# Places of the buckets from rows of 64 source nodes in the edge sort of a graph network kernel

## Chip, core and metric

The kernel runs on one core of a Trainium2 chip (trn2). The metric is the device time of one execution in microseconds. The runs of the kernel before took 11377.37, 11384.52 and 11390.43 us, so their median is 11384.52.

## What is computed

A graph has N = 6250 nodes with 32 features and E = 200,000 edges (`src`, `dst`, three pseudo coordinates, one weight). Two residual layers are applied, each to `relu(layernorm(x))`:

```
h = relu(layernorm(x))
x = x + spline_network(h, edges, edge_attr_3)     # three spline convolutions, sums over src
h = relu(layernorm(x))
mi = zeros.at[dst].add(e * h[src]); mo = zeros.at[src].add(e * h[dst])
x = x + four tanh layers of concat(mi, mo, h)
```

The first layer sums over all edges of one source node, the second over both ends. The kernel therefore first sorts the edges, in two orders at once. The rank order goes by source node. The bucket order goes by pairs (block of 256 source nodes, block of 512 destination nodes). The change is in this sort alone.

## The kernel before

**Layout.** The edges lie on 128 partitions with ET = 1568 columns. A column is a tile of 128 edges, and a step takes STEP = 8 columns, so there are STEPS = 196 steps. The upper part of a source number, `hi = src >> 6`, has HI = 98 values (rows of 64 sources), the lower part, `lo`, has 64. The block of a source, `sa = src >> 8`, has NA = 25 values, the block of a destination, `sd`, has ND = 13 and one more for padding (ND1 = 14). So a histogram tile has ROWS = 98 + 25 = 123 rows and COLS = 64 + 14 = 78 columns, and eight tiles fill two banks of PSUM (`acc_s`).

**First stage: count pass (lines 304 to 424).** SP loads the edges and then writes blanks into the DRAM tables and the edge rows. VectorE makes `src_hi16`, `src_lo`, `src_block16` and `dst_block16`, and fp32 copies `src_hi` and `src_block`. `bucket_cells` (L279 to L285) then compares the eight columns of a step with a row of numbers. This gives `hot_row` (98 rows for `hi` and 25 for `sa`) and `hot_col` (64 and 14). `count_up` (L287 to L291) adds `hot_row^T x hot_col` into `acc_s` with eight matmuls. The weights `hot_row[:, half, :, q]` are read at a stride of STEP values. `hot_row` and `hot_col` have two buffers, handed over by `s_hot` and `s_free`.

**Second stage: tables (L451 to L605).** VectorE turns the counts into starts: for each source its first rank and first group, for each bucket its first place (`start_all`, `start_b`). It then does the first layer norm and finds the bucket of each tile (`past_end`). TensorE turns `src_hi` and `src_block` in 24 full and 2 rest transposes (L570), ScalarE copies them to fp16 (L551), and SP writes them to `hi_rows` in DRAM (L592), where a row is one tile. The square root of the norm (L553) comes after these copies on ScalarE. GpSimd sends 64 scatters of group information (`group_info`, L462) and waits for them before the stage ends.

**Third stage: sort (L634 to L771).** For each step SP broadcasts the numbers of the step's 1024 edges to all partitions: `hi_rows_in` (two kinds, L642) and `rows_both` (98 partitions with `hi`, 25 with `sa`, L646). VectorE's `hots` (L666) compares them with the row number of a partition (`hot_turned`, fp32, L670) and with the values of the own edges (`same_hi`, `same_a`, L659), makes the cells again (L282) and masks both with `before` (L664). TensorE counts the step (L289) and gives, for each tile, the running start through `hot_turned` and `start_table` (L744), plus the number of earlier equal edges through `same_hi` (L746) and `same_a` (L748). VectorE's `places` picks the own column (`chosen`, `chosen_b`, L686) and adds up (L692, L693). The results are the rank index `rank_idx` (L699) and the bucket index `bucket_idx` (L700). ScalarE keeps the tables (L721) and stages the edge's row (L726). GpSimd sends eight indirect scatters for a step (`edges_by_rank<-rank_stage,rank_idx`, L765), 1568 in all. Stage and index have DEEP = 4 buffers, given back by `s_sent`. VectorE makes the hots of step k + 1 before the places of step k (L708).

After the sort come the tables of the groups, the three convolutions and the second layer. They follow behind barriers.

## Time and profile before

| what | value |
|---|---|
| runs, median | 11384.52 us (11377.37 to 11390.43) |
| profiled execution: span from first to last instruction | 11351.5 us |
| profiled execution: time of its own | not listed; 33.0 us lie between its span and the median |
| TensorE (PE) busy | 8343.0 us (73%) |
| VectorE (DVE) busy | 7972.5 us (70%) |
| GpSimd (POOL) busy | 6850.3 us (60%) |
| ScalarE (ACT) busy | 4364.6 us (38%) |
| granted TensorE clock, mean | 0.737 of full |

The engines' shares are means over stages that have different limits. The first slices of the page hold the sort: GpSimd is busy at 7 tenths there, VectorE at 5 to 7, TensorE at 5 to 6, with a granted clock of 5 tenths. In a timeline each line has the start, the duration, engine, line, operation and tiles, and in brackets the idle time before it and what ended it. Where neighbouring instructions of VectorE overlap in the records by some 0.08 us, the second was issued before the first had drained.

### The profile page before, as it was taken

Reading aid. Unit: us, or ns where it says so; the run is one execution under the profiler, and the core shown is the slowest. Engines: PE = TensorE matmul, PEld = TensorE weight load, DVE = VectorE, ACT = ScalarE, POOL = GpSimd, SP = SyncE. Lnnn points to the kernel's source line nnn. Section 1 sums busy time; section 2 is a strip of 40 time slices with the busy share of each in tenths; the row PEclk is TensorE's granted clock in tenths of the full one; section 3 lists DMA queues with packets and bytes.
Section 4 is the critical chain, followed back from the end, with each engine's and each line's share of the span. In section 5 each row is a group of like instructions: output and inputs, shape, how many; then the busy total and the mean of one; then the engine's idle time right before and its main releaser. Section 6 shows DMA issues by size and latency. Waiting matters only on the chain. (4 is left out here: it accounts for less than half of the span.)

```text
span 11351.5 us, 410865 instructions
## 1 busy us (share of the span) xinstructions
PE 8343.0 (73%) x149059; PEld 7488.9 (66%) x149060; DVE 7972.5 (70%) x18151; ACT 4364.6 (38%) x11249; POOL 6850.3 (60%) x6842
## 2 busy tenths in 40 slices
PE   6666666666574566565679959898987788888888
PEld 6566655555463555555568847777776688888886
DVE  5577777776574444444458848888887788888887
ACT  0010000000352333333346624444444566666665
POOL 0277777777334777777777717777775334343333
PEclk6555555555555787787789969999999777777777
DMA  1033333332102333333332212222221344444432
GB/s 39 15 75 67 68 68 67 67 68 61 23 9 62 112 111 111 111 115 109 115 103 82 77 29 62 62 62 62 62 62 52 111 127 126 127 126 128 126 129 96
DMA packets 825177, 932.53 MB, mean 82 GB/s; under 512 B 336620, under 2 KB 581924, under 8 KB 824590
## 3 DMA queue, kind: packets, MB, share of 16 engines
q1 hardware_dynamic: 641290, 726.84, 22.9%
q0 software_dynamic: 183808, 204.63, 7.2%
q8 instruction: 50, 0.82, 0.0%
q14 instruction: 29, 0.23, 0.0%
HBM read 610.68 MB, written 134.61 MB: 66 GB/s over the span
## 5 line engine op out<-in xcount | busy, mean ns | idle before, releaser
L765 POOL DMA_INDIRECT edges_by_rank<-rank_stage,rank_idx x1568 | 1821.5, 1162 | 505.2 <-issue 475.8
L1427 POOL DMA_INDIRECT c_near_ranked<-h_rows,c_idx x1568 | 1664.9, 1062 | 477.7 <-issue 477.1
L1552 ACT ACTIVATE c_products<-c_pa 125x512 f32<-125x512 f32 x2368 | 1222.6, 603 | 1794.7 <-PE c_pa L1596 1778.7
L1879 POOL DMA_INDIRECT edges_b<-c_send_rows,c_send_idx x1184 | 1310.1, 1106 | 396.1 <-issue 355.0
L1596 PE MATMUL c_pa<-c_near_apart,c_basis 32*125 32x128 f32 x18944 | 744.9, 294 | 1013.5 <-DVE c_near_apart L1515 911.3
L289 PE MATMUL acc_s<-hot_col,hot_row 128*123 128x78 f16 x3136 | 757.0, 410 | 956.2 <-ACT start_table L721 839.9
L2527 PE MATMUL acc_mi_mo<-msg,hot_e 128*128 128x32 bf16 x11328 | 1364.5, 191 | 115.1 <-DVE hot_e L2406 99.8
L1596 PEld LDWEIGHTS c_pa<-c_near_apart,c_basis 32*125 32x125 f32 x18944 | 638.1, 195 | 1132.2 <-issue 1132.2
L289 PEld LDWEIGHTS acc_s<-hot_col,hot_row 128*123 128x123 f16 x3136 | 718.8, 320 | 990.7 <-issue 853.6
L2527 PE MATMUL acc_mi_mo<-msg_rest,hot_e 128*128 128x32 bf16 x11328 | 1338.0, 182 | 0.0
L2527 PE MATMUL acc_mi_mo<-msg_low,hot_e 128*128 128x32 bf16 x11328 | 1336.9, 182 | 0.0
L1607 PE MATMUL c_py<-c_products,c_weights 125*64 125x128 f32 x18944 | 1212.4, 283 | 0.0
L2527 PEld LDWEIGHTS acc_mi_mo<-msg,hot_e 128*128 128x128 bf16 x11328 | 1058.2, 101 | 229.0 <-issue 151.0
L2475 POOL TENSOR_TENSOR msg<-got,edges 128x256 f32<-128x256 f32 x472 | 347.9, 737 | 1425.3 <-DVE got L2396 1425.3
L1607 PEld LDWEIGHTS c_py<-c_products,c_weights 125*64 125x64 f32 x18944 | 1068.9, 141 | 58.0 <-issue 0.2
L2527 PEld LDWEIGHTS acc_mi_mo<-msg_rest,hot_e 128*128 128x128 bf16 x11328 | 1076.9, 104 | 0.0
L2527 PEld LDWEIGHTS acc_mi_mo<-msg_low,hot_e 128*128 128x128 bf16 x11328 | 1024.7, 100 | 0.0
L1497 DVE STREAM_TRANSPOSE c_near<-c_near_runs 128x2048 f32<-128x2048 f32 x74 | 271.4, 3667 | 1068.0 <-DMA c_near_runs<-near_by_rank,c_near_run_idx 1031.0
L744 PE MATMUL pg_s<-start_table,hot_turned 123*128 123x78 f32 x3136 | 1018.2, 446 | 0.0
L2038 ACT ACTIVATE c_products<-c_pa 125x256 f32<-125x256 f32 x2368 | 710.7, 384 | 799.2 <-PE c_pa L2121 799.2
L2404 DVE TENSOR_SCALAR hot_e<-iota,edges 128x512 bf16<-128x512 f16 x1888 | 772.8, 409 | 201.0 <-PE acc_mi_mo L2527 199.3
L2430 ACT ACTIVATE hot_s<-rows,minus_node 128x1024 bf16<-128x1024 f16 x472 | 542.1, 1148 | 937.4 <-PE pg L2510 928.8
(402 smaller groups left out, 21082.3 us busy)
## 6 DMA issues: line engine op xcount, KB each, us to landing
own_d<-hparts SPq DMA_DIRECT2D x1888, 96.0 KB
rows<-local_rows SPq DMA_DIRECT2D x472, 256.0 KB, 3.9
hi_rows_in<-hi_rows SPq DMA_DIRECT2D x392, 256.0 KB
c_dst_rows_in<-dst_rows SPq DMA_DIRECT2D x148, 512.0 KB
near_by_rank<-c_near_ranked SPq DMA_DIRECT2D x98, 768.0 KB
rows_both<-hi_rows SPq DMA_DIRECT2D x196, 196.0 KB
near_h<-c_near_h SPq DMA_DIRECT2D x74, 512.0 KB
c_near<-near_h SPq DMA_DIRECT2D x148, 256.0 KB, 2.7
```

The source lines that it names most:

```text
L289: last = pe.matmul(acc[0:ROWS, bank, at:at + COLS], hot_row[:, half, :, q], hot_col[:, half, :, q], start=False, stop=True, skip_group_che ...
L744: pe.matmul(pg[:, half, bank, at:at + COLS], turned[0:ROWS, half, q * P:(q + 1) * P], table[0:ROWS, half, bank, at:at + COLS], start=True, ...
L765: pool.indirect_dma_start(g.ranked, bass.IndirectOffsetOnAxis(idx[:, r, q:q + 1], 0), stage[:, r, q, :], None, bounds_check=last_rank, oob ...
L1427: pool.indirect_dma_start(near[:, b, q, :], None, g.h1_rows, bass.IndirectOffsetOnAxis(idx[:, b, q:q + 1], 0), bounds_check=last_node, oob ...
L1552: last = act.activation(by_round[:, half, r, rnd], pa[0:K3, r, 0:TR * P].rearrange("p (f e) -> p f e", f=width), ACT.Copy)
L1596: last = pe.matmul(pa[0:K3, r, 0:TR * P].rearrange("p (f j s) -> p f j s", j=TR, s=2)[:, :, j, :], basis[at, q // HALF, q % HALF, :], apar ...
L1607: last = pe.matmul(py[n * width:(n + 1) * width, 0:P], weights[:, f, :], outer[:, half, f, :], start=(f < KP), stop=(f >= width - KP))
L1879: pool.indirect_dma_start(g.edges_b, bass.IndirectOffsetOnAxis(sending.idx[:, n, q:q + 1], 0), sending.rows[:, n, q, :], None, bounds_chec ...
L2038: last = act.activation(by_round[:, half, r, rnd], pa[0:K3, r, 0:TR * P].rearrange("p (e f i) -> p e f i", e=REP, f=F)[:, 0], ACT.Copy)
L2404: dve.tensor_scalar(hot_e[:, gr % 2, q, 0:DST_SB], g.iota16[:, :], g.edges[:, ds(t, 1), 1:2].rearrange("p a b -> p (a b)"), None, ALU.is_e ...
L2430: act.activation(hot_s[:, half, j, :], rows[:, half, 0, :], ACT.Square, bias=minus[:, j:j + 1]).then_inc(s_square, 1)
L2527: last = pe.matmul(acc[:, ds(sb0 * (nj * F) + (j * F + col), F)], hot_e[:, b, q, hot0 + j * P:hot0 + (j + 1) * P], part[:, b, q, side * F: ...
```

## The change

The buckets get no rows and no comparisons of their own any more. Each of the 98 rows of 64 sources now also has 14 columns for the destination blocks, and a row's first place in a bucket is computed once: the bucket's start plus the counts of the earlier rows of the same block (`rows_of`, `block_of_row`, `earlier_row`, three small matmuls). The 25 rows for `sa` go, and with them `src_block16`, `rows_both`, `same_a`, `chosen_b`, `tot_b`, `start_b` and one kind of `hi_rows`. `hot_row` is padded with zeros to 128 rows. The row numbers are written to DRAM in the first stage by one transfer straight from `src_hi16`, with the eight tiles of a step innermost, so the transposes and their copies go. `rows`, `same` and `turned` have the tile innermost too, and the mask is expanded once (`before_t`). The 64 scatters of group information are issued by GpSimd at the beginning of the sort and waited for at its end.

```diff
-        g.hi_rows = nc.dram_tensor("hi_rows", (2, ET, P), F16).ap()
+        g.hi_rows = nc.dram_tensor("hi_rows", (STEPS, P, STEP), F16).ap()
...
-    hot_row, hot_col = sb("hot_row", [P, 2, ROWS, STEP], F16), sb("hot_col", [P, 2, COLS, STEP], F16)
+    before_t = sb("before_by_tile", [P, P, STEP], F16)
+    hot_row, hot_col = sb("hot_row", [P, 2, P, STEP], F16), sb("hot_col", [P, 2, COLS, STEP], F16)
...
     def bucket_cells(eng, k, half):
-        for hot, first, n, of in ((hot_row, 0, HI, hi16), (hot_row, HI, NA, sa16), (hot_col, 0, 64, lo),
-                                  (hot_col, 64, ND1, sd16)):
+        for hot, first, n, of in ((hot_row, 0, HI, hi16), (hot_col, 0, 64, lo), (hot_col, 64, ND1, sd16)):
...
-            last = pe.matmul(acc[0:ROWS, bank, at:at + COLS], hot_row[:, half, :, q], hot_col[:, half, :, q],
+            last = pe.matmul(acc[:, bank, at:at + COLS], hot_row[:, half, :, q], hot_col[:, half, :, q],
...
+            sp.wait_ge(s_hi, 1)
+            with nc.allow_non_contiguous_dma(reason="eight tiles of a lane at a time"):
+                sp.dma_start(g.hi_rows.rearrange("s p t -> p s t"),
+                             hi16[:, :].rearrange("p (s t) -> p s t", t=STEP)).then_inc(s_hi_out, 16)
             sp.wait_ge(s_copied, 1)
             sp.wait_ge(s_cells, 1)
             sp.dma_start(g.edge_rows.rearrange("(p t) w -> p t w", p=P), edge[:, :, :]).then_inc(s_edge_out, 16)
...
+            st.add(dve.memset(hot_row[:, :, HI:P, :], 0.0))
...
+            st.add(dve.tensor_copy(before_t[:, :, :], g.before[:, :].unsqueeze(2).to_broadcast([P, P, STEP])))
...
             dve.sem_inc(s_first, 1)
             dve.sem_inc(s_ends, 1)
-            st.add(dve.tensor_scalar(start_b[:, 0, 64:64 + ND], tiles[:, :], float(P), None, ALU.mult))
+            st.add(dve.tensor_scalar(block_start[:, :], tiles[:, :], float(P), None, ALU.mult))
             st.do(dve.tensor_tensor(start_all[:, 0, 0:64], first_e[:, :], beyond[:, :], ALU.add))
+            dve.sem_inc(s_block, 1)
+            dve.wait_ge(s_row_start, 1)
+            st.do(dve.tensor_copy(start_all[:, 0, 64:64 + ND], pg[0:HI, 1, 1, 0:ND]))
...
-            for m in range(2 * NTR):
-                n = min(P, ET - m // 2 * P)
-                act.wait_ge(s_tr, m + 1)
-                if m >= 4:
-                    act.wait_ge(s_out[m % 4], m // 4 * 16)
-                act.activation(rows16[0:n, m % 4, :], ptr[0:n, m % 2, 0:P], ACT.Copy).then_inc(s_tr16, 1)
             act.wait_ge(s_var, 1)
             act.activation(g.std[:, :], g.var[:, :], ACT.Sqrt).then_inc(s_std, 1)
...
+            pe.wait_ge(s_block, 1)
+            pe.matmul(pg[0:HI, 1, 1, 0:ND], block_of_row[:, :], block_start[:, :], start=True, stop=False)
+            pe.matmul(pg[0:HI, 1, 1, 0:ND], earlier_row[:, :], tot_row[:, :], start=False, stop=True).then_inc(s_row_start, 1)
...
+            sp.wait_ge(s_hi_out, 16)
             sp.wait_ge(s_tab, 1)
...
-                    for kind in range(2):
-                        sp.dma_start(rows[:, half, kind, :],
-                                     g.hi_rows[kind:kind + 1, ds(k * STEP, STEP), :].rearrange("o t e -> o (t e)")
-                                     .to_broadcast([P, STEP * P])).then_inc(s_row[half], 16)
-                    for kind, first, n in ((0, 0, HI), (1, HI, NA)):
-                        sp.dma_start(rows_both[first:first + n, half, :],
-                                     g.hi_rows[kind:kind + 1, ds(k * STEP, STEP), :].rearrange("o t e -> o (t e)")
-                                     .to_broadcast([n, STEP * P])).then_inc(s_row[half], 16)
+                    sp.dma_start(rows[:, half, :, :], g.hi_rows[ds(k, 1), :, :].to_broadcast([P, P, STEP])
+                                 ).then_inc(s_row[half], 16)
...
-                dve.tensor_scalar(turned[0:ROWS, half, :], rows_both[0:ROWS, half, :], row_no[0:ROWS, :], None,
+                dve.tensor_scalar(turned[:, half, :, :], rows[0:HI, half, :, :], g.nodecol[0:HI, 0:1], None,
                                   ALU.is_equal).then_inc(s_turned, 1)
-                st.add(alike(same[:, half, :, :], rows[:, half, 0, :], hi16, k))
-                st.add(alike(same_b[:, half, :, :], rows[:, half, 1, :], sa16, k))
+                st.add(dve.tensor_tensor(same[:, half, :, :], rows[:, half, :, :],
+                                         hi16[:, ds(k * STEP, STEP)].unsqueeze(1).to_broadcast([P, P, STEP]),
+                                         ALU.is_equal))
                 bucket_cells(dve, k, half)
                 st.wait()
                 dve.sem_inc(s_row_free, 1)
-                earlier(same[:, half, :, :])
-                st.add(earlier(same_b[:, half, :, :]))
+                st.add(dve.tensor_tensor(same[:, half, :, :], same[:, half, :, :], before_t[:, :, :], ALU.mult))
...
                 for q, (bank, at) in enumerate(cells):
-                    pe.matmul(pg[:, half, bank, at:at + COLS], turned[0:ROWS, half, q * P:(q + 1) * P],
-                              table[0:ROWS, half, bank, at:at + COLS], start=True, stop=False)
-                    pe.matmul(pg[:, half, bank, at:at + 64], same[:, half, q, :], hot_col[:, half, 0:64, q],
-                              start=False, stop=False)
-                    last = pe.matmul(pg[:, half, bank, at + 64:at + COLS], same_b[:, half, q, :],
-                                     hot_col[:, half, 64:COLS, q], start=False, stop=True)
+                    pe.matmul(pg[:, half, bank, at:at + COLS], turned[:, half, :, q],
+                              table[0:HI, half, bank, at:at + COLS], start=True, stop=False)
+                    last = pe.matmul(pg[:, half, bank, at:at + COLS], same[:, half, :, q], hot_col[:, half, :, q],
+                                     start=False, stop=True)
...
         @block.gpsimd
         def _(pool):
             g.open_sent(pool, s_sent)
+            last_group = held(pool, "last_group", NCK * P - 1)
+            for q in range(64):
+                pool.indirect_dma_start(g.group_info, bass.IndirectOffsetOnAxis(first_u[:, q:q + 1], 0),
+                                        info[:, q, :], None, bounds_check=last_group,
+                                        oob_is_err=False).then_inc(s_scat, 16)
```

## Rows read from the trace of the kernel before

**Rows 1.** Windows, the sort: busy time and count of each engine, granted clock.
```profile
560.00:2835.00 2275.00, 1411.31 (x7840) 1378.73 (x7840) 1642.54 (x3525) 214.84 (x585) 1791.88 (x1538) 0.50 0.33 68
```

**Rows 2.** Waits in 600 to 2800 us: total, times, longest.
```profile
POOL edges_by_rank L765 <- issue: 454.2, 1491, 0.3
```

**Rows 3.** Timeline of GpSimd, first and last scatters of the sort.
```profile
574.92 1.19 POOL L765 DMA_INDIRECT edges_by_rank<-rank_stage,rank_idx  x1 [27.82 <-DVEq L702]
...
2853.66 0.97 POOL L765 DMA_INDIRECT edges_by_rank<-rank_stage,rank_idx  x1 [0.30 <-issue]
...
2872.80 0.97 POOL L765 DMA_INDIRECT edges_by_rank<-rank_stage,rank_idx  x1 [0.30 <-issue]
```

**Rows 4.** Timeline of one sort step, GpSimd and VectorE.
```profile
1202.51 1.16 POOL L765 DMA_INDIRECT edges_by_rank<-rank_stage,rank_idx  x1 [0.30 <-issue]
1202.80 0.75 DVE L670 TENSOR_SCALAR hot_turned<-rows_both,row_number 123x1024 f32<-123x1024 f16 x1 [0.40 <-DVE bucket_idx L700]
...
1203.46 1.22 DVE L659 TENSOR_TENSOR same_hi<-hi_rows_in,src_hi 128x1024 f16<-128x1024 f16 x1
1203.98 1.54 POOL L765 DMA_INDIRECT edges_by_rank<-rank_stage,rank_idx  x1 [0.30 <-issue]
1204.60 1.22 DVE L659 TENSOR_TENSOR same_a<-hi_rows_in,src_block 128x1024 f16<-128x1024 f16 x1
```

**Rows 5.** Lines by form, 600 to 2800 us: busy, mean ns, idle before.
```profile
L659 DVE TENSOR_TENSOR same_hi<-hi_rows_in,src_hi 128x1024 f16<-128x1024 f16 x189 | 229.3, 1213 | 0.0
...
L664 DVE TENSOR_TENSOR same_hi<-same_hi,before 128x1024 f16<-128x1024 f16 x189 | 128.6, 680 | 0.0
...
L282 DVE TENSOR_TENSOR hot_row<-src_hi,num_row 128x784 f16<-128x784 f16 x189 | 105.1, 556 | 0.0
L282 DVE TENSOR_TENSOR hot_col<-src_lo,num_row 128x512 f16<-128x512 f16 x189 | 78.3, 414 | 0.0
...
L282 DVE TENSOR_TENSOR hot_row<-src_block,num_row 128x200 f16<-128x200 f16 x189 | 47.6, 252 | 0.0
...
L282 DVE TENSOR_TENSOR hot_col<-dst_block,num_row 128x112 f16<-128x112 f16 x189 | 38.8, 205 | 0.0
```

**Rows 6.** Timeline of the count pass, the first comparison of two following steps.
```profile
427.82 0.57 DVE L282 TENSOR_TENSOR hot_row<-src_hi,num_row 128x784 f16<-128x784 f16 x1 [0.59 <-PE acc_s L289]
...
429.62 0.57 DVE L282 TENSOR_TENSOR hot_row<-src_hi,num_row 128x784 f16<-128x784 f16 x1 [0.60 <-PE acc_s L289]
```

**Rows 7.** Timeline of TensorE at the clock 0.50: sort, then a later gather.
```profile
1205.88 0.69 PE L744 MATMUL pg_s<-start_table,hot_turned 123*128 123x78 f32 x2
...
1206.36 0.30 PE L746 MATMUL pg_s<-hot_col,same_hi 128*128 128x64 f16 x1
...
1206.48 0.21 PE L748 MATMUL pg_s<-hot_col,same_a 128*128 128x14 f16 x1
...
6775.43 3.28 PE L2101 MATMUL c_pt<-t_parts,c_dst_hot 128*128 128x78 bf16 x48 [3.38 <-DVE c_t_chosen L1931]
```

**Rows 8.** Timeline around the table stage, and landing of line 598.
```profile
208.07 0.39 SPq L342 DMA_DIRECT2D edge_rows<-edge  x1
...
452.60 1.15 POOL L462 DMA_INDIRECT group_info<-info_s,first_group_u  x1 [10.09 <-issue]
...
466.75 1.28 ACT L553 ACT_TABLE_LOAD   x1
...
468.33 0.48 DVE L140 RECIPROCAL ln_var<-ln_std 128x52 f32<-128x52 f32 x1 [5.82 <-ACT ln_std L553]
...
484.19 0.39 SPq L598 DMA_DIRECT2D tab_b<-block_of_tile  x1
...
536.68 0.96 POOL L462 DMA_INDIRECT group_info<-info_s,first_group_u  x1 [0.30 <-issue]
...
545.02 2.09 POOL L183 DMA_DIRECT2D spare<-in_edge_weight  x4 [7.38 <-POOLq L453]
...
DMA to landing us min/median/max: 10.9/10.9/10.9
```

More of the change, by code:

```diff
@@ L67 @@
 FAR = 6.5e7
-ROWS, COLS = HI + NA, 64 + ND1
-assert ROWS <= P
+COLS = 64 + ND1
+assert HI <= P and 1 << SRC_SHIFT == 4 * 64
 EPS = 1e-5
@@ L557, in _ @@
             pe.wait_ge(s_all, 1)
-            pe.matmul(pg[0:NA, 0, 0, 0:STEP * ND1], pick_b[0:ROWS, :], tot_all[:, :, :].rearrange("p c n -> p (c n)"),
-                      start=True, stop=True).then_inc(s_tot_b, 1)
+            pe.matmul(pg[0:NA, 0, 0, 0:ND], rows_of[:, :], tot_row[:, :], start=True, stop=True).then_inc(s_tot_b, 1)
             pe.wait_ge(s_tot, 1)
@@ L588, in _ @@
                          .to_broadcast([P, NBUCK])).then_inc(s_ends_in, 16)
-            for m in range(2 * NTR):
-                n = min(P, ET - m // 2 * P)
-                sp.wait_ge(s_tr16, m + 1)
-                sp.dma_start(g.hi_rows[m % 2, m // 2 * P:m // 2 * P + n, :],
-                             rows16[0:n, m % 4, :]).then_inc(s_out[m % 4], 16)
-            for m in range(4):
-                sp.wait_ge(s_out[m], -(-(2 * NTR - m) // 4) * 16)
+            sp.wait_ge(s_hi_out, 16)
             sp.wait_ge(s_tab, 1)
@@ L607, in sort_edges @@
     idx_b = sb("bucket_idx", [P, ET], U32)
-    rows = sb("hi_rows_in", [P, 2, 2, STEP * P], F16)
-    rows_both, turned = sb("rows_both", [P, 2, STEP * P], F16), sb("hot_turned", [P, 2, STEP * P])
-    same, same_b = sb("same_hi", [P, 2, STEP, P], F16), sb("same_a", [P, 2, STEP, P], F16)
+    rows = sb("hi_rows_in", [P, 2, P, STEP], F16)
+    turned = sb("hot_turned", [HI, 2, P, STEP])
+    same = sb("same_hi", [P, 2, P, STEP], F16)
     table = sb("start_table", [P, 2, 2, HALF * COLS])
-    chosen, chosen_b = sb("chosen", [P, 64, STEP]), sb("chosen_b", [P, ND1, STEP])
+    chosen = sb("chosen", [P, COLS, STEP])
     place = sb("place_s", [P, 2 * STEP])
@@ L656, in _ @@
             dve.sem_inc(s_row_free, 2)
-            def alike(out, of, column, k):
-                return dve.tensor_tensor(out, of.rearrange("p (t e) -> p t e", t=STEP),
-                                         column[:, ds(k * STEP, STEP)].unsqueeze(2).to_broadcast([P, STEP, P]),
-                                         ALU.is_equal)
-            def earlier(both):
-                return dve.tensor_tensor(both, both, g.before[:, :].unsqueeze(1).to_broadcast([P, STEP, P]), ALU.mult)
             def hots(k, half, filled):
-                st = Steps(dve, s_hots, k * 3)
-                dve.wait_ge(s_row[half], filled * 64)
+                st = Steps(dve, s_hots, k * 2)
+                dve.wait_ge(s_row[half], filled * 16)
                 dve.wait_ge(s_gat, k + 1)
-                dve.tensor_scalar(turned[0:ROWS, half, :], rows_both[0:ROWS, half, :], row_no[0:ROWS, :], None,
+                dve.tensor_scalar(turned[:, half, :, :], rows[0:HI, half, :, :], g.nodecol[0:HI, 0:1], None,
                                   ALU.is_equal).then_inc(s_turned, 1)
-                st.add(alike(same[:, half, :, :], rows[:, half, 0, :], hi16, k))
-                st.add(alike(same_b[:, half, :, :], rows[:, half, 1, :], sa16, k))
+                st.add(dve.tensor_tensor(same[:, half, :, :], rows[:, half, :, :],
+                                         hi16[:, ds(k * STEP, STEP)].unsqueeze(1).to_broadcast([P, P, STEP]),
+                                         ALU.is_equal))
                 bucket_cells(dve, k, half)
@@ L719, in step @@
                 act.wait_ge(s_gat, k + 1)
-                for first, n, kept in ((0, 64, of_s), (64, ND1, of_b)):
-                    last = act.activation(by_tile(table[0:ROWS, half, :, :])[:, :, :, first:first + n],
-                                          by_tile(acc[0:ROWS, :, 0:HALF * COLS])[:, :, :, first:first + n], ACT.Copy,
-                                          scale=kept[0:ROWS, :])
-                last.then_inc(s_table, 1)
+                act.activation(table[0:HI, half, :, :], acc[0:HI, :, 0:HALF * COLS], ACT.Copy).then_inc(s_table, 1)
                 act.wait_ge(s_sent[r], i * (STEP * 16) + 16)
```

115 lines of the change are left out of this document (45 added, 70 removed).

## The prediction

> **What bounds the kernel now.** I read the windows first, to separate the stages. The sort runs from about 560 to 2873 us. GpSimd is the busiest engine in it, 1791.88 us of 2275, and TensorE has a granted clock of 0.50 there, its level of 1.2 GHz [rows 1]. The waits of that stretch come next. GpSimd waits only for "issue", 454 us in 1491 pieces of 0.3 us, so it sends its scatters back to back and waits for nobody [rows 2]. **The sort is paced by GpSimd's 1568 scatters**. The first starts at 574.92 and the last at 2872.80, with 1567 intervals of 1.466 us between them. At the end, where VectorE has finished, fifteen intervals take 2872.80 - 2853.66, 1.276 us each [rows 3]. Undisturbed, the chain would take 1567 x 1.276 = 2000 us. It takes 2297.9, so 298 us, or 1.52 us for each of the 196 steps, are something else.
>
> The timeline of one step shows what [rows 4]. A scatter that starts at 1203.98 takes 1.54 us instead of 0.97. Its excess of 0.57 is what the comparison `same_hi` of 1203.46 still has to run, up to where `same_a` starts at 1204.60 (0.62). The one of 1202.51 (1.16) meets `hot_turned`. So a scatter that begins while VectorE runs an operation with both inputs in SBUF waits until that operation ends. The wait grows with the length of the operation, and the chance to meet it does so too.
>
> The count pass (80 to 442 us) is bound by TensorE. A step takes 429.62 - 427.82 = 1.80 us for eight matmuls, 0.225 each, and VectorE idles 0.59 of it [rows 6]. After the sort nothing is touched: what the sort saves, the end of the kernel saves.
>
> **The change, part by part.**
>
> *Count pass, 196 steps.* VectorE loses the comparison of 25 block rows (252 ns, some 0.17 from start to start, since neighbours overlap by 0.08 [rows 5]). By itself this is hidden, as TensorE is the bound. TensorE's weights go from 123 to 128 columns, zero padded, still read at a stride of 8 values. No row has this load, so I bound it. Above: if loading costs by the column, 0.225 x 128/123 = 0.234, which gives +0.07 us a step, +14 us. Below: a contiguous 16-bit load of 128 columns with 78 moving columns at the same clock runs at 3.28/48 = 0.068 us a matmul [rows 7]; then VectorE bounds with 0.48 + 0.34 + 0.13 = about 0.94 a step, and 196 x (1.80 - 0.94) = -168 us. The moving side stays strided, however. `same_hi`'s matmul, 128 columns of weights and 64 strided moving ones, is followed by the next one after 1206.48 - 1206.36 = 0.12 us [rows 7], 1.9 ns a column, so 78 columns take 0.148 and a step 1.18. It is the nearest row, with full-width 16-bit weights in this very tensor layout on the moving side. I take 196 x (1.80 - 1.18) = **-121 us**.
>
> *Table stage.* The 24 transposes of `hi` and `sa`, ScalarE's copies and SP's 26 small writes go. They delay VectorE today: it waits 5.8 us for the root, behind those copies, of which the table load takes 1.28 and the root itself 0.25 [rows 8]: -4 us. Two chained matmuls for the row starts, with their waits, come in: about 1.5 us by the other round trips. The write of `hi_rows` becomes one transfer of 25,088 pieces of 16 bytes on SP's queue, where the edge rows are issued today (208 us [rows 8]), and ahead of these. Priced from `tab_b`'s 1920 small pieces, which land 10.9 us after the issue [rows 8] (120 for each of the 16 DMA engines, so at most 0.09 each), 1568 pieces per engine are at most 142 us. With the shorter count pass the table stage ends near 372, 164 us after the issue. So the write is just hidden, the count pass being its cover, and the edge rows behind it add little. Each 0.01 us more for a piece would cost 16 us. I take 0, with 0 to +40.
>
> *The 64 scatters move* from the table stage into the sort, at the head of GpSimd's queue, ahead of all 1568. Today they start at 452.60, the last at 536.68 (1.335 apart), the next stage's first transfer is issued at 545.02 and the first sort scatter starts at 574.92 [rows 3, 8]. After the change the table stage ends with `tab_b`: 484.19 + 10.9 - 4 + 1.5, and the sort starts at about 493. GpSimd then needs 2.6 us for its spare transfers and 64 x 1.335 = 85.4, so the first sort scatter starts at 581, with its indices long ready (today they take 30 us from the stage's start). The cover that hides the sort's start-up is now the scatters, and the cover that hid the scatters, VectorE's table work, is given up in return: **+6 us** (0 to +15). If the scatters did not bound, the same move would give some 50 us; they do.
>
> *Sort, 196 steps.* VectorE loses `same_a` twice (comparison and mask), the 200-element cells and half the double products. The remaining `same_hi` has its broadcast moved so that both inputs are contiguous in the last dimension, the form of the cell comparison, which takes 556 ns for 784 elements and 414 for 512 [rows 5]. Extrapolated, 1024 take 0.69 us instead of 1213 ns, 0.61 from start to start. TensorE, ScalarE and the broadcast reads (256 KB instead of 758 a step) get lighter, all beside GpSimd and worth nothing in themselves. What counts is the excess, which goes with the sum of squared lengths. Before: 2 x 1.14^2 + 0.48^2 + 0.17^2 + 0.34^2 + 0.13^2 + 2 x 0.60^2 = 3.7. Half of it over a request each 1.4 us is 1.32 us a step; the 1.52 measured leaves 0.20 for `hot_turned`. After: 0.61^2 + 0.48^2 + 0.34^2 + 0.13^2 + 0.60^2 = 1.1, so 0.39 to 0.41, with 0.20 some 0.61. Saved: 0.91 x 196 = 178. The phase of the two engines repeats from step to step and is not random, so this is a mean that one pattern can miss. I take **-165 us**, with 0 and -298 as the ends. Should the comparison keep its 1213 ns, the sum is 2.0, the excess 0.97 and the gain 108.
>
> **Sum.** -121 + 6 - 165 = -280 us. The profiled span of 11351.5 becomes 11071.5. The profiled execution has no other time shown, and the median of the three runs, 11384.5, lies 33.0 above its span, so the forecast is 11384.5 - 280 = about **11105 us**.
>
> **Rivals.**
>
> *The wider weights load no faster* (0.25). For it: the count pass's 0.225 may come from the stride, since the fast rows all have contiguous weights. Then +10 stands in place of -121: 11236 us.
>
> *The scatters are not freed* (0.09). What stretches them could be their own traffic or a single operation that stays, such as `hot_turned`. Against it: excess and remaining length agree in rows 4, and the interval returns to 1.276 where VectorE is quiet. The loop would stay and the time be 11384.5 - 121 + 6 = 11270, or 11400 with the first rival. The Trainium skill (SBUF — State Buffer, "Who interferes with whom") infers that a `tensor_tensor` does not stall the writing of descriptors, only a GpSimd operation that reads SBUF; by the inference this rival would win. The scatter of 1203.98 beside a `tensor_tensor` speaks against it.
>
> *Slower: the turned weights* (0.04). `hot_turned` becomes fp32 weights at a stride of 32 bytes. Today a pair of its matmuls takes 1206.36 - 1205.88 = 0.48 us [rows 7]; with 0.148 for the other and 1.18 for the count a step is 6.2 us of TensorE beside GpSimd's 10.8. It bounds from a pair of 1.06 us on, and makes the kernel slower from 1.25, 2.6 times today's. At three times (1.45) a step is 14.0 us, the sort 445 us longer than now, and the time 11715. The contiguous reading of today's rows leaves it open. A doubling, which stride 8 may already cost the count pass, is not enough.
>
> **How the numbers follow.** The forecast case has 0.62 and a range of its own of 11030 to 11190. The range reaches down to 11015 (count at VectorE's pace, excess nearly gone) and up to 11275, over the first rival and the second; the last rival, the double failure and the tails are left out. A measurement of this kernel tells about 0.2%, 23 us, from no change. Faster 0.92, within it 0.04 (double failure), slower 0.04.
>
> **What would show it.** Right: the count pass ends near 320 instead of 442; matmuls there are 0.15 apart. The cell comparisons no longer wait 0.59. `same_hi` takes about 0.69 us. Scatters average near 1.05 us instead of 1.16, still back to back, over some 2130 us. The first sort scatter starts about 139 us after the count pass ends, where it is 133 now. Wrong: count matmuls 0.22 or more apart; `same_hi` at 1.2; GpSimd waiting for VectorE's indices with TensorE busy throughout (last rival); or scatters stretched as before beside shorter operations.

## The result and the profile after

The changed kernel took 11346.8 us (median of 7 runs, 11342.6 to 11357.8) beside 11384.5 us (7 runs, 11377.2 to 11390.4). The ratio is 0.9972, 95% interval 0.9962 to 0.9983: 0.28% faster. The forecast was 11105 us with a range of 11015 to 11275, so 242 of the 280 us expected did not come. The profiled execution took 11345.4 us over a span of 11343.6, 7.9 us less than the span of before. That one lies 33 us under its median, so the two spans understate the gain of the medians, 37.7 us. Which stage those 30 us belong to can't be read, and the table below is of the spans.

| stage, us | before | after | difference | forecast |
|---|---|---|---|---|
| count pass ends (the table stage's first memset) | 442.4 | 344.4 | -98.0 | -121 |
| from there to the first sort scatter | 132.5 | 145.0 | +12.5 | +6 |
| first to last sort scatter | 2297.9 | 2366.2 | **+68.3** | **-165** |
| from there to the end of the span | 8478.7 | 8488.0 | +9.3 | 0 |

The last row lay between 8476.8 and 8502.8 us in all kernels of this study. Nothing is changed there, so it is a spread of 26 us.

These lines answer to those shown of before. First the waits of GpSimd and VectorE's lines by form, 600 to 2800 us [rows 2, 5]:

```profile
POOL edges_by_rank L723 <- issue: 441.6, 1450, 0.3
```

```profile
L723 POOL DMA_INDIRECT edges_by_rank<-rank_stage,rank_idx x1450 | 1759.5, 1213 | 441.6 <-issue 441.6
```

The same view of the kernel before has this line:

```profile
L765 POOL DMA_INDIRECT edges_by_rank<-rank_stage,rank_idx x1496 | 1745.1, 1167 | 455.7 <-issue 454.2 <-DVEq L702 0.9 <-ACT rank_stage L726 0.6
```

VectorE's costliest lines of the changed kernel:

```profile
L645 DVE TENSOR_TENSOR chosen<-pg_s,hot_col 128x624 f32<-128x624 f32 x181 | 146.1, 807 | 628.5 <-PE pg_s L701 628.5
L630 DVE TENSOR_SCALAR hot_turned<-hi_rows_in,nodecol 98x1024 f32<-98x1024 f16 x181 | 136.5, 754 | 88.3 <-DVE bucket_idx L659 88.3
L638 DVE TENSOR_TENSOR same_hi<-same_hi,before_by_tile 128x1024 f16<-128x1024 f16 x182 | 124.3, 683 | 0.0
L632 DVE TENSOR_TENSOR same_hi<-hi_rows_in,src_hi 128x1024 f16<-128x1024 f16 x181 | 123.7, 684 | 0.0
L283 DVE TENSOR_TENSOR hot_row<-src_hi,num_row 128x784 f16<-128x784 f16 x182 | 101.8, 559 | 0.0
```

VectorE got all that it was meant to: the comparison takes 684 ns instead of 1213, and VectorE now waits 628 us for TensorE in this stretch. GpSimd is still never late for anything (its waits are issue alone, 0.3 us a scatter). Yet its scatters take longer, 1213 ns on average where they took 1167. The timelines of one step, GpSimd and then VectorE [rows 4], show the reason:

```profile
1203.43 0.97 POOL L723 DMA_INDIRECT edges_by_rank<-rank_stage,rank_idx  x1 [0.30 <-issue]
1204.71 1.25 POOL L723 DMA_INDIRECT edges_by_rank<-rank_stage,rank_idx  x1 [0.30 <-issue]
1206.26 2.56 POOL L723 DMA_INDIRECT edges_by_rank<-rank_stage,rank_idx  x1 [0.30 <-issue]
1209.12 0.97 POOL L723 DMA_INDIRECT edges_by_rank<-rank_stage,rank_idx  x1 [0.31 <-issue]
```

```profile
1205.08 0.75 DVE L630 TENSOR_SCALAR hot_turned<-hi_rows_in,nodecol 98x1024 f32<-98x1024 f16 x1 [0.40 <-DVE bucket_idx L659]
1205.75 0.68 DVE L632 TENSOR_TENSOR same_hi<-hi_rows_in,src_hi 128x1024 f16<-128x1024 f16 x1
1206.35 0.56 DVE L283 TENSOR_TENSOR hot_row<-src_hi,num_row 128x784 f16<-128x784 f16 x1
1206.83 0.42 DVE L283 TENSOR_TENSOR hot_col<-src_lo,num_row 128x512 f16<-128x512 f16 x1
1207.16 0.20 DVE L283 TENSOR_TENSOR hot_col<-dst_block,num_row 128x112 f16<-128x112 f16 x1
1207.29 0.68 DVE L638 TENSOR_TENSOR same_hi<-same_hi,before_by_tile 128x1024 f16<-128x1024 f16 x1
```

These six operations of VectorE follow each other without a gap. Such a row is called a burst here, and the place where one operation ends and the next starts is a boundary. A boundary is open if a scatter that waits gets in there, and shut if it goes on waiting. The scatter of 1206.26 starts 0.51 us into `same_hi`. It doesn't get in where `same_hi` ends, nor at the three boundaries behind it, but only at the end of the mask (1207.97): 2.56 us, 1.59 over its 0.97. Counted over the trace, in 143 steps a scatter waits 1.57 to 1.60 us like this, and in 47 steps one that starts in `hot_turned` waits 2.23 to 2.39. **Of 190 bursts none let a scatter in before its end.** Before, the same kind of boundary let it in: 132 of 132 times behind `hot_turned`, 62 of 62 behind `same_hi`, 132 of 132 behind `same_a`, 62 of 62 between the two `hot_row`, and 100 of 132 between the two masks. The time over 0.97 us adds up to 1.88 us a step, where it was 1.53.

The count pass [rows 6, 7]: two of VectorE's steps, and the loads of TensorE's weights (lines by form, 100 to 340 us).

```profile
331.18 0.57 DVE L283 TENSOR_TENSOR hot_row<-src_hi,num_row 128x784 f16<-128x784 f16 x1 [0.39 <-PE acc_s L290]
...
332.35 0.57 DVE L283 TENSOR_TENSOR hot_row<-src_hi,num_row 128x784 f16<-128x784 f16 x1
...
333.76 0.57 DVE L283 TENSOR_TENSOR hot_row<-src_hi,num_row 128x784 f16<-128x784 f16 x1 [0.39 <-PE acc_s L290]
```

```profile
L290 PEld LDWEIGHTS acc_s<-hot_col,hot_row 128*128 128x128 f16 x1441 | 187.3, 148 | 52.5 <-DVE hot_col L283 43.7
```

A weight load takes 148 ns; the same view of before shows this:

```profile
L289 PEld LDWEIGHTS acc_s<-hot_col,hot_row 128*123 128x123 f16 x1042 | 234.0, 321 | 6.3 <-DVE hot_col L282 6.3
```

Two steps take 2.58 us, 1.29 each, where a step took 1.80. Around the table stage, GpSimd and SP [rows 3, 8]:

```profile
392.15 2.29 POOL L183 DMA_DIRECT2D spare<-in_edge_weight  x4 [47.66 <-POOLq L456]
394.74 1.06 POOL L712 DMA_INDIRECT group_info<-info_s,first_group_u  x1 [0.30 <-issue]
...
427.69 3.49 POOL L712 DMA_INDIRECT group_info<-info_s,first_group_u  x1 [0.30 <-issue]
...
489.39 1.02 POOL L723 DMA_INDIRECT edges_by_rank<-rank_stage,rank_idx  x1 [0.30 <-issue]
...
2855.56 0.97 POOL L723 DMA_INDIRECT edges_by_rank<-rank_stage,rank_idx  x1 [0.31 <-issue]
```

```profile
207.49 0.46 SPq L342 DMA_DIRECT2D hi_rows<-src_hi  x1
...
380.34 0.39 SPq L572 DMA_DIRECT2D tab_b<-block_of_tile  x1
```

The moved scatters run from 394.74 up to the first of the sort at 489.39. Six of them meet VectorE's first bursts and take 2.50 to 3.49 us.

### The profile page after: what moved, and what is told of

Same layout as the page of the kernel before. It is cut to its first block and busy times, and to the rows that moved or that the text cites. A ratio compares the mean times of both kernels' runs of the same rounds, so it can differ in the third digit from the quotient of the medians.

```text
span 11343.6 us, 404656 instructions
## 1 busy us (share of the span) xinstructions
PE 7994.7 (70%) x147465; PEld 7079.9 (62%) x147466; DVE 7428.5 (65%) x17162; ACT 4309.5 (38%) x11027; POOL 6929.7 (61%) x6842
## 5 line engine op out<-in xcount | busy, mean ns | idle before, releaser
L723 POOL DMA_INDIRECT edges_by_rank<-rank_stage,rank_idx x1568 | 1889.9, 1205 | 477.6 <-issue 477.6
L290 PE MATMUL acc_s<-hot_col,hot_row 128*128 128x78 f16 x3136 | 515.2, 327 | 1280.8 <-ACT start_table L679 1221.0
L290 PEld LDWEIGHTS acc_s<-hot_col,hot_row 128*128 128x128 f16 x3136 | 407.3, 148 | 1383.0 <-issue 1249.9
L699 PE MATMUL pg_s<-start_table,hot_turned 98*128 98x78 f32 x3136 | 931.8, 426 | 0.0
L699 PEld LDWEIGHTS pg_s<-start_table,hot_turned 98*128 98x128 f32 x3136 | 908.6, 338 | 0.2
```

The costliest lines, as they stand in the source:

```text
L290: last = pe.matmul(acc[:, bank, at:at + COLS], hot_row[:, half, :, q], hot_col[:, half, :, q], start=False, stop=True, skip_group_check=True)
L699: pe.matmul(pg[:, half, bank, at:at + COLS], turned[:, half, :, q], table[0:HI, half, bank, at:at + COLS], start=True, stop=False)
L723: pool.indirect_dma_start(g.ranked, bass.IndirectOffsetOnAxis(idx[:, r, q:q + 1], 0), stage[:, r, q, :], None, bounds_check=last_rank, oob ...
```

## The experiments

All kernels compute the whole output. "Loop" is the time from the first to the last sort scatter, "excess" what the scatters take over 0.971 us, for each of 196 steps. A ratio is to the kernel before, run beside it on the same chip; the medians of the kernel before lay between 11353 and 11389 us.

**E1, openings.** A one-element memset behind each operation of the burst but the mask.

```diff
+            def gap(half):
+                dve.memset(spare[:, half, at[half] % 5:at[half] % 5 + 1], 0.0)
...
                                   ALU.is_equal).then_inc(s_turned, 1)
+                gap(half)
```

> The changed kernel with a one-element memset of a spare cell behind each of VectorE's two-input operations of a sort step (hot_turned, same_hi, hot_row, both hot_col). Theory A (two-input operations that run fast and stand with no opening between them keep a scatter waiting until the whole burst is over): the memsets open the burst, a scatter waits for one operation only, the time over 0.97 us falls from 1.88 us a step to 0.6 to 1.0, the sort's first to last scatter goes from 2366 us to 2150 to 2200 and the kernel to 11130 to 11190 us, though VectorE is busier. Rival B (the wait goes by the phase of the requests or by the length of VectorE's work, whatever stands in it): within 20 us of 11347, or slower by the memsets.

Measured: 11066.7 us, ratio 0.9742 (0.9729 to 0.9756). Excess 0.49, loop 2094 us. Every boundary let the waiting scatter in.

**E2, no instruction added:** `st.do` in place of `st.add`, so that each operation waits for the one ahead (and `same_hi` for `hot_turned`).

> The changed kernel, where each of the same operations waits on a semaphore for the one ahead of it, so that VectorE runs empty between them and no instruction is added. Theory A: an empty VectorE is an opening as well: the excess falls to 0.6 to 1.0 us a step and the kernel to 11130 to 11200 us. If the opening has to be another instruction, only the memsets of the other run work and this one stays at 11347 plus at most 10. Rival B: within 20 us of 11347.

Measured: 11084.2 us, ratio 0.9762 (0.9749 to 0.9775), excess 0.54, loop 2104 us. An empty VectorE is an opening as well.

**E3, a slow comparison:** `hi16` replaced by a float32 `hi` in `same_hi`.

> The changed kernel with the comparison same_hi against the float32 copy of the column, so that it runs at about one element a cycle (about 1213 ns instead of 684). It computes the same. Theory A (the fast form is what shuts the scatters out): a scatter that meets same_hi gets in at its end at the latest, the sort's 2366 us fall to 2200 to 2310 and the kernel to 11180 to 11290 us though VectorE does 0.53 us more a step. Rival B (length of the burst): scatters wait 0.53 us longer, 196 x 0.53 = 104 us at most, 11350 to 11450 us.

Measured: 11454.4 us, ratio 1.0083 (1.0069 to 1.0097). The comparison took 1218 ns. The scatters waited 2.11 to 2.13 us for the mask's end in 144 steps and 2.78 to 2.80 in 46: excess 2.38. Here theory A, in the form that a fast operation shuts the scatters out, fell. The burst is shut whatever its speed, and costs its length.

**E4, the count pass alone,** on the kernel before:

```diff
-    hot_row ... = sb("hot_row", [P, 2, ROWS, STEP], F16)
+    hot_row ... = sb("hot_row", [P, 2, P, STEP], F16)
+            st.add(dve.memset(hot_row[:, :, ROWS:P, :], 0.0))
-            last = pe.matmul(acc[0:ROWS, bank, at:at + COLS], ...
+            last = pe.matmul(acc[:, bank, at:at + COLS], ...
```

> The kernel before with hot_row 128 columns wide (30 more, zeroed once) and nothing else of the change. By the two traces the count pass gave 98 us: 11384.5 - 98 = 11286 us, with the table stage and the sort (2298 us from first to last scatter) as before. If the gain of the count pass needs the smaller VectorE part (no third comparison) too, the pass gives less, 30 to 70 us; if the sort's excess hangs on the phase of its start, the sort moves by tens of us here too, without a change of its own work.

Measured: 11258.9 us, ratio 0.9914 (0.9899 to 0.9929), 94 us. The first sort scatter starts at 491.28 (574.92 before), and the loop took 2265 us against 2298 with the same sort. The table stage's first memset stands at 360.58, where it was 442.41, so the count pass itself gives 82 us. **This one edit alone is worth more than the whole change**, which had 0.9972. On this chip the changed kernel took 11352.1 us (E5), so the rest of the change took 93 us back.

**E5, the changed kernel again.**

> The changed kernel itself, beside the kernel before on the chip of this call. Before measured 11353 us in the last call and 11384 us in the first result, so a chip or a program's placing is worth some 30 us. If that is common to all kernels, the ratio stays at 0.9972 (0.996 to 0.998). If the 30 us lie in the sort of the kernel before alone (a phase), the ratio moves to 0.999 to 1.0, while the sort of the changed one stays at 2366 us and its excess at 368 us.

Measured: 11352.1 us (11 runs), before 11367.0 (21 runs), ratio 0.9990 (0.9981 to 0.9999). The changed kernel's sort is the same to 0.1 us (2366.1). The medians of the kernel before differ by up to 36 us (11353 and 11367 on this one chip), those of the changed one by 5, which leaves the gain between 0.1 and 0.3%. E4, and E10 with its memsets, found the sort of before at 2265 us with 1.36 of excess, so at least part of that spread is in the sort's phase.

**E6, one opening,** behind `same_hi` alone.

> The changed kernel with one memset alone, behind the comparison same_hi; the other four boundaries of the burst stay without one. Theory A (a boundary without another instruction is shut, each for itself): the scatters asked for during same_hi (three steps in four) get in at its end, 0.05 us later instead of 1.6, those asked for during hot_turned at the same place, 0.7 to 0.85 us, instead of 2.3; the next scatter then meets the mask, at most 0.35 us. Excess 0.4 to 0.7 us a step instead of 1.88, sort 2110 to 2170 us, kernel 11100 to 11160. Rival C (something in the head of the burst decides for all its boundaries, as all were open in the kernel before): the one memset opens either nothing (11350) or everything, also the boundaries that have none.

Measured: 11105.7 us, ratio 0.9775 (0.9761 to 0.9790), excess 0.62, loop 2121 us. The first boundary stayed shut (0 of 46), the one with the memset let in 190 of 190: an opening works where it is. No waiting scatter came to a boundary behind the memset, so whether those were open is not shown.

**E7, a slow operation more.** The form of before, column broadcast innermost, into an unread tile.

> The changed kernel with one comparison more behind same_hi, into a tile that nobody reads, in the form of the kernel before: the column broadcast along the innermost dimension, 1213 ns. Theory D (an operation of that form lets a scatter in at its own start and end, which is why all boundaries of before were open): scatters asked for during same_hi get in at its end or at the extra operation's end, excess 0.6 to 1.6 us a step, kernel 11100 to 11330 us, faster than the changed one although VectorE does 1.13 us more a step. Rival (only an instruction that does not shut the port opens it): scatters wait for the longer burst, 1.13 us more on each step, about 196 x 1.13 = 220 us: 11560 us.

Measured: 11578.1 us, ratio 1.0191 (1.0175 to 1.0206), excess 2.95. All boundaries stayed shut; theory D fell.

**E8, `hot_row` in two operations.**

> The changed kernel with hot_row made by two operations (73 and 25 rows of places) instead of one, as the kernel before had two, both writing that tile one behind the other. The boundary between the two was open in the kernel before, 62 times of 62. If it is this form, or the number of operations in the burst, that opens a boundary, scatters asked for during same_hi get in 0.4 to 0.5 us after its end (excess 1.0 to 1.3 us a step, kernel 11170 to 11260 us). If not, the burst is 0.05 to 0.1 us longer and the kernel at 11350 to 11380 us.

Measured: 11369.3 us, ratio 1.0002 (0.9992 to 1.0011), excess 1.92: shut at all boundaries, the one between the two parts too.

**E9, the scatters split** on top of E1: `for q in range(28)` in the table stage, `range(28, 64)` at the head of the sort.

> The changed kernel with the five memsets, and 28 of the 64 group scatters issued in the table stage again, as soon as their indices are there (about 354 us; 28 x 1.31 = 37 us, until the stage's end at 391), the other 36 at the head of the sort (47 us, until about 440, where the sort's first indices are ready at 415 to 420). First sort scatter at 440 to 445 us instead of 478.8, nothing else moved: 11066.7 - 37 = 11030 us (11020 to 11045). Rival: the first scatters hold GpSimd or the queue past the stage's end, or the head of the sort is itself the limit: first sort scatter at 465 or later, 11050 to 11067.

Measured: 11040.9 us, ratio 0.9694 (0.9681 to 0.9708). The first group scatter starts at 353.51, the first sort scatter at 446.38.

**E10, the kernel before with openings.**

> The kernel before with memsets behind each two-input operation of hots (eight boundaries). Its boundaries were nearly all open already (387 of 420), so theory A gives little: the 32 scatters that missed one mask's end gain 0.6 us each, 20 us, less the memsets' time where a scatter waits through one; kernel at 0.997 to 1.001 of the one before, its excess at 260 to 300 us (the slow comparisons are waited for to their ends). Then, with both kernels opened, the change is worth about 11345 - 11067 = 280 us, of which 200 in the sort. If the memsets open more than the boundaries (a scatter gets in sooner than at an operation's end), the kernel before gains 100 us or more too.

Measured: 11332.7 us, ratio 0.9955 (0.9940 to 0.9971), excess 1.36, loop 2266 us. Its boundaries were open already. What is left is mostly waiting for the two operations of 1213 ns, of which the change removes one and shortens the other.

**E11, the order of before changed.** `same_a` and its mask go behind the first mask, each waiting for the one ahead.

> The kernel before with its operations in another order: hot_turned, same_hi, two hot_row, two hot_col, same_hi's mask, then (VectorE waits for the end of each) same_a and its mask. The first burst is now as in the changed kernel, in the forms of before. If the form of an operation (hot_turned on 123 partitions, the column broadcast innermost) holds the boundaries open, scatters go on entering at the end of the operation they meet and the time stays within 0.4% of before (0.996 to 1.004). If it was the second slow comparison in the burst, they shut here as in the changed kernel: each step's scatter waits 1.6 to 2.7 us more, and the kernel comes out 1 to 2% slower.

Measured: 11216.3 us, ratio 0.9853 (0.9838 to 0.9868), better than the forecast said: excess 0.73, loop 2141 us. The first burst has the make-up of the changed one in the forms of before, and it was open: 130 of 130 behind `hot_turned`, 64 of 64 behind `same_hi`, 130 of 130 between the two `hot_row`. GpSimd, then VectorE:

```profile
1206.10 1.30 POOL L765 DMA_INDIRECT edges_by_rank<-rank_stage,rank_idx  x1 [0.30 <-issue]
1207.71 0.97 POOL L765 DMA_INDIRECT edges_by_rank<-rank_stage,rank_idx  x1 [0.30 <-issue]
```

```profile
1206.01 0.56 DVE L282 TENSOR_TENSOR hot_row<-src_hi,num_row 128x784 f16<-128x784 f16 x1
1206.48 0.25 DVE L282 TENSOR_TENSOR hot_row<-src_block,num_row 128x200 f16<-128x200 f16 x1
```

The scatter of 1206.10 starts in the first of the two and takes 0.33 us over its 0.97. That is about what was left until the second started, with no gap between them. So something of the forms of before kept the burst open, and it wasn't the second slow comparison. The next four runs took one difference at a time; they and E16 and E17 are single executions, where up to 21 executions of the kernel before on one chip lay within 38 us of each other.

**E12, `hot_turned` on 128 partitions.**

```diff
-    turned = sb("hot_turned", [HI, 2, P, STEP])
+    turned = sb("hot_turned", [P, 2, P, STEP])
-                dve.tensor_scalar(turned[:, half, :, :], rows[0:HI, half, :, :], g.nodecol[0:HI, 0:1], None,
+                dve.tensor_scalar(turned[:, half, :, :], rows[:, half, :, :], g.nodecol[:, 0:1], None,
...
-                    pe.matmul(pg[:, half, bank, at:at + COLS], turned[:, half, :, q],
+                    pe.matmul(pg[:, half, bank, at:at + COLS], turned[0:HI, half, :, q],
```

> The changed kernel with hot_turned made on all 128 partitions instead of 98 (before: 123). If a burst that begins with an operation on few partitions is what stays shut, boundaries open as in the kernel before and the kernel comes to 11100 to 11200 us; otherwise all boundaries stay shut, excess 1.88 us a step, 11340 to 11360 us.

Measured: 11065.2 us (before 11373.4 on that chip). Excess 0.47, loop 2090 us. Every boundary that a scatter came to was open: 143 of 143 behind `same_hi`, 47 of 47 behind `hot_turned`. No work was taken away and 30 partitions were added.

**E13, a tile of its own for `hot_turned`.**

> The changed kernel where hot_turned reads a tile of its own, filled by a second DMA a step, as rows_both was before, instead of the tile that same_hi reads right behind it. If two neighbouring operations on one source tile (or the number of transfers in flight) matter, boundaries open and the kernel comes to 11100 to 11200 us; otherwise excess 1.88 us a step, 11340 to 11365 us.

Measured: 11348.9 us, excess 1.88, all shut.

**E14, the slow operation right behind `hot_turned`.**

> The changed kernel with the unread comparison in the old form (column broadcast innermost, 1213 ns) between hot_turned and same_hi, not behind same_hi as in the run of 11578 us. In the kernel before, and in its version with two bursts, an operation of this form stood right behind hot_turned and every boundary of the burst was open. If that place decides, scatters enter at the end of what they meet (excess under 1.3 us a step, kernel 11130 to 11300 us though VectorE does 1.13 us more a step); otherwise the longer burst is waited through, 11540 to 11600 us.

Measured: 11570.5 us, excess 2.95, all shut.

**E15, `hot_turned` last.**

> The changed kernel with hot_turned last in hots, behind the mask, instead of first; same operations, no memset. If hot_turned at the head decides over the burst, the boundaries behind same_hi, hot_row and hot_col open and the kernel comes to 11100 to 11200 us. If all fast neighbours shut each other out, a scatter waits until the end of hot_turned instead of the mask's: the same 1.6 to 2.5 us or up to 0.6 more, 11340 to 11450 us.

Measured: 11088.2 us, excess 0.60, loop 2116 us. The boundaries behind `same_hi` and `hot_row` let in 46 of 46 and 142 of 142. The one before `hot_turned` let in 46 of 46 too. So an operation on 98 partitions does not shut what stands ahead of it.

**E16 and E17, 112 and 113 partitions.** Both are E12 with another bound of `hot_turned`, and that bound is the only difference between the two.

```diff
-                dve.tensor_scalar(turned[0:112, half, :, :], rows[0:112, half, :, :], g.nodecol[0:112, 0:1], None,
+                dve.tensor_scalar(turned[0:113, half, :, :], rows[0:113, half, :, :], g.nodecol[0:113, 0:1], None,
```

> The changed kernel with hot_turned made on 112 partitions. The burst stayed shut behind a hot_turned on 98 partitions and was open behind one on 123 (before) and 128 (e12). Theory G: it is shut when hot_turned leaves one of the eight groups of 16 partitions wholly out; 112 are seven groups, so the burst is shut: excess 1.88 us a step, 11340 to 11360 us. Rival: the threshold lies elsewhere between 98 and 123 (open here, 11065 us), or hot_turned has to differ from the next operation's partitions by little. The Trainium skill (GPSIMD Engine) has each of GpSimd's eight cores own 16 partitions; the runs here cannot show that this is why.

> As the run with 112 partitions, with one more: 113, which touch the eighth group of 16. Theory G: the burst is open, excess 0.45 to 0.6 us a step, 11050 to 11080 us. Rival, if the threshold lies between 113 and 123: shut, 11340 to 11360 us.

Measured: 11333.6 us with 112, 11063.2 with 113. **One partition more makes the kernel 270 us faster.** GpSimd's line in 600 to 2500 us and a step's timelines, with 112:

```profile
L723 POOL DMA_INDIRECT edges_by_rank<-rank_stage,rank_idx x1253 | 1520.3, 1213 | 381.6 <-issue 381.6
```

```profile
1205.34 0.68 DVE L632 TENSOR_TENSOR same_hi<-hi_rows_in,src_hi 128x1024 f16<-128x1024 f16 x1
```

```profile
1205.85 2.56 POOL L723 DMA_INDIRECT edges_by_rank<-rank_stage,rank_idx  x1 [0.30 <-issue]
```

and with 113:

```profile
L723 POOL DMA_INDIRECT edges_by_rank<-rank_stage,rank_idx x1424 | 1467.7, 1031 | 433.8 <-issue 433.8
```

```profile
1217.03 0.68 DVE L632 TENSOR_TENSOR same_hi<-hi_rows_in,src_hi 128x1024 f16<-128x1024 f16 x1
```

```profile
1217.54 1.01 POOL L723 DMA_INDIRECT edges_by_rank<-rank_stage,rank_idx  x1 [0.30 <-issue]
```

In both a scatter starts 0.51 us into `same_hi`, with the same burst behind it. It takes 2.56 us in one and 1.01 in the other.

**E18, both edits:** E12 with the split of E9, no memset.

> The best of what was found: hot_turned on 128 partitions (e12) and 28 of the 64 group scatters in the table stage (e9), without any memset. e12 and e1 took the same time, and e9 gained 26 us on e1 by its medians on two chips (11067 to 11041), 32 by the start of the sort: 11065 - 32 = 11033 us (11020 to 11050), 0.967 to 0.971 of the kernel before. If the two gains overlap (the head of the sort waits for something else), 11050 to 11065.

Measured: 11026.9 us (11019.8 to 11036.8), ratio 0.9704 (0.9691 to 0.9717). It beats both kernels, by 334 us the one of before on its chip. Its loop of 2089 us repeats E12's, and its time is a median of five executions.

## Why the prediction was wrong

**What bounds: right.** The sort is paced by GpSimd's scatters, and their excess is VectorE's doing. E12 cuts the loop by 208 us against the kernel before with TensorE's work as it is in the changed kernel.

**The step that failed** is the sentence "So a scatter that begins while VectorE runs an operation with both inputs in SBUF waits until that operation ends". It was read from two scatters of before [rows 4], and the formula of squared lengths rests on it. One of them stood at an open boundary. The other, of 1202.51, had begun 0.29 us before `hot_turned` did, so it is no instance of the sentence. The sentence holds in the kernel before (488 of 520 boundaries over its trace). In the changed one the scatter waits to the end of the burst, and the excess is 1.88 us a step where 0.61 was forecast, since `hot_turned` at its head had shrunk from 123 to 98 partitions. The change took 25 block rows away, and the prediction costed that part of it at nothing. A burst of same_hi, hot_row, two hot_col and the mask is 1.59 us from the place at which most scatters start, in place of five lengths counted one by one.

**The size, where the rule holds: nearly right.** The forecast was 0.61 us of excess a step and 165 us less; E12 has 0.47 and a loop 208 us shorter, E6 0.62. E12's 11065 us lie inside the range. So with open bursts the forecast would have been some 40 us too high. The range's end of no gain in the sort was not low enough: the sort lost 68 us, and no mechanism by which shorter operations could cost more was looked for. One side figure does not follow from its own formula: with the comparison at 1213 ns, half of 2.0 over 1.4 us plus 0.20 is 0.92 of excess and a gain of 118 us, not 0.97 and 108.

**The rivals.** The first fell with E4: the wide load is faster. The second named the nearest outcome, scatters not freed, for other reasons (own traffic, or a single operation such as `hot_turned`), and its 11270 us is still 77 us too low, as it left the loop as it was. That `hot_turned` matters was in it, but by its length and not by its partitions. The inference of the Trainium skill (SBUF — State Buffer, "Who interferes with whom") that a `tensor_tensor` does not stall the writing of descriptors was set aside there because of one scatter, and the runs bear that out. In E15 no `hot_turned` stands ahead of `same_hi`, and the 46 scatters that begin in `same_hi`, a `tensor_tensor`, still take 0.30 to 0.33 us over their 0.97, up to where it ends. The slower rival stayed away: `hot_turned`'s pair of matmuls takes 0.45 us and a tile 0.59, where a pair bounds from 1.06.

**Count pass: the term was a fifth too large.** The matmuls are 0.146 us apart, as forecast (0.148). A step takes 1.29 us and not 1.18, because VectorE and TensorE, with two buffers, wait for each other: VectorE 0.39 us in each second step. That makes -98 in place of -121. The padding gives most of it: in E4, which has nothing else of the change, the pass ends 82 us earlier (a step takes 1.38 us), and the other 16 go with VectorE's smaller part, which the prediction had called hidden. The Trainium skill (TensorE: Matmul & The Clock Gate, on weight-path perf modes) asks for exactly 128 weight columns and not fp32; the two load rows above agree, at a stride too, which no row of before had shown.

**Table stage and moved scatters:** +12.5 in place of +6. From its first memset to `tab_b` the table stage takes 36.0 us (41.8 before), a gain of 5.8 where 2.5 were expected. The write of `hi_rows` was hidden, as forecast. From the first of the 64 scatters to the sort's first it took 94.6 us instead of 85.4, as shut bursts of the sort's first steps hold six of them for 2.50 to 3.49 us. In E12, with open bursts, it took 83.3 and the first sort scatter starts 133.5 us after the count pass, 1 us more than before. Taking the table stage's cover away altogether was dear: E9 and E18 issue 28 there and win 32 us of start.

**Settled and open.** Shown: between 112 and 113 partitions of the operation at the head the bursts change from shut to open; an idle VectorE opens the place where it stands, and so does a memset of 59 ns. That a memset has 128 partitions is not what does it, since `same_hi`, `hot_row` and `hot_col` have them too and stay shut behind `hot_turned`. An operation on 98 partitions at the end of the burst does no harm to what is ahead of it. The Trainium skill (GPSIMD Engine Reference, Specifications) has each of GpSimd's eight cores own 16 partitions. The threshold falls where the eighth of them comes in, and that agrees with it, but that this is the cause is argued and not shown. Open is also which property of the memset matters, whether other operations than this `tensor_scalar` shut a burst when they leave partitions out, whether the count of partitions matters or which ones they are, and why 32 of 132 boundaries between the masks of before were shut, where both operations have 128 partitions.

## What to carry to other kernels

Where GpSimd issues indirect transfers back to back, look at each scatter that takes longer than its undisturbed 0.97 us, and at which of VectorE's ends it gets in: that decides whether one operation is paid or the whole burst. Let the operation at the head of a burst run on all 128 partitions, or put a tiny memset or a wait behind it and between the others. A shut burst is paid in its full length: 0.53 us more of `same_hi` cost 98 us of the loop in E3. So shortening the operations did not make up for shutting the burst. And where TensorE bounds, pad 16-bit weights to 128 columns, also strided ones.

## What the hardware showed that was not expected

- A `tensor_scalar` of VectorE on 98 or 112 partitions at the head of a burst keeps GpSimd's scatters out of the boundaries behind it, for 1.57 to 2.39 us a step. With 113 in place of 112 the kernel takes 270 us less.
- A memset of one element for each partition, 59 ns, opens the boundary where it stands (E6, 190 of 190).
- A wait of VectorE for its own last operation opens it too (E2, 0.9762).
- Weights of 128 columns in float16 at a stride of 16 bytes load in 148 ns, those of 123 columns in 321, with a granted clock of 0.50 (1.2 GHz) in both. The profile shown of the changed kernel has no usable clock record in this stretch; the windows of E5, the same kernel, do (100 to 340 us):

```profile
100.00:340.00 240.00, 230.85 (x1447) 187.09 (x1446) 192.25 (x543) 2.39 (x1) 7.29 (x2) 0.50 0.40 39
```

- The write of `hi_rows`, 25,088 pieces of 16 bytes, was done in some 40 us, where the bound taken had been 142. The transfer view of the changed kernel, 208 to 260 us in 40 slices, has 30 nearly full ones, most at some 10 GB/s, before the larger pieces of the edge rows start:

```profile
DMA  7999999999999999999999999999953955996100
GB/s 83 23 12 6 11 10 9 7 9 10 11 8 9 8 12 9 10 12 7 11 15 13 9 11 9 8 11 9 6 4 3 406 116 203 434 391 261 43 0 0
DMA packets 25442, 2.90 MB, mean 56 GB/s; under 512 B 25280, under 2 KB 25314, under 8 KB 25314
```
